# A one-core ViT block kernel: x loaded and turned one tile at a time, token weights centred on the way out of PSUM, gates in three groups

### What does this kernel compute?

```python
patches = patchify(x)                          # 64 x 16 x 768
h = layernorm(patches @ W.T + b) * ln_w + ln_b
# attention: L = 16 tokens, 12 heads of width 16
q, k, v = split(ln(h) @ Wqkv + bqkv, 3)
params  = (silu(h @ Wb1) @ Wb2).reshape(B, L, 12, 5)
inter   = tanh(sigmoid(p0) * sigmoid(p2) * cos(pi*tanh(p1) - pi*tanh(p3))) * temp
gate    = sigmoid(inter)
q_f, k_f = elu(q) + 1, elu(k) + 1
kv  = cumsum(k_f (x) v * (1 + gate));  z = cumsum(k_f)
out = ln(q_f . kv / (sum(q_f * z) + 1e-6), mn_w, mn_b)
h = layernorm(h + out @ Wproj + bproj)
# feed-forward with ternary weights and 8-bit activations
up, g = split(bitlinear(h, w_in, g_in), 2)
h = layernorm(h + bitlinear(silu(g) * up, w_out, g_out))
```

### What was edited?

x is loaded as eight units of 384 KB, one for each tile (eight images in all three channels, 96 partitions), through six slots; units six and seven wait for a slot. Each unit is reordered, turned and copied out by itself, and an embedding needs only its own unit. The token weights get a row sum from TensorE (a product with a column of -1), VectorE copies that column out, and ScalarE and VectorE take three chunks each out of PSUM already scaled and centred. The gates go in groups of two, three and three tiles. Some small loads change queues. The first run of filler matmuls has 13 instead of 18, filler in front of later calls 17 instead of 9, and the lists of calls of all engines have a new order.

```diff
-    GROUPS = (4, 4)
+    GROUPS = (2, 3, 3)
+    IPT = N_IMG // TILES
+    XP = IPT * CH * GRID
+    SLOTS = 6
...
-        xT = sb("xT", [P, HALVES, KC, TPH * P])
+        xT = sb("xT", [P, TILES, KC, P])
...
+        def evac_x(copy, t, u):
+            ins = copy(xT[:, t, u:KC:2, :].rearrange("p c (n a w) -> p c n a w", a=GRID, w=GRID),
+                       ps[:, u, 0:GRID * XP].rearrange("p (w n c a) -> p c n a w", w=GRID, c=CH, a=GRID))
...
+            def load_x(t):
+                src = x[IPT * t:IPT * (t + 1)].rearrange("n c (a b) w -> (n c a) (b w)", a=GRID)
+                if t >= SLOTS:
+                    sp.wait_ge(s["xo"], t - SLOTS + 1)
+                sp.dma_start(x_in[0:XP, t % SLOTS, :], src).then_inc(l_x[t], 16)
...
# ScalarE
-            def tokw_evac(i):
-                act.wait_ge(s["wT"], i + 1)
-                for k in range(2 * i, 2 * i + 2):
-                    a.activation(tokwT[:, k, :], ps[:, 5 + i, (k % 2) * D:(k % 2 + 1) * D], ACT.Identity,
-                                 accum_out=wsum[:, k:k + 1]).then_inc(s["w_copy"], 1)
+            def tokw_evac(k):
+                act.wait_ge(s["w_sum"], k // 2 * 2 + 2)
+                a.activation(tokwT[:, k, :], tokw_ps(k)[0], ACT.Identity,
+                             bias=wsum[:, k:k + 1], scale=float(D)).then_inc(s["wta"], 1)
...
# ScalarE's list, after, about the third group
+            gate_sin(1)
+            gate_tanh(2)
+            gate_end(1)
...
+            gate_params(2)
...
+            gate_sin(2)
+            xq_evac(0)
+            attn_square(2)
             v_evac(6)
+            o_square(4)
+            swish(0)
+            gate_end(2)
...
# VectorE
-            def centre_tokw(i):
-
-                for k in range(2 * i, 2 * i + 2):
-                    dve.wait_ge(s["w_copy"], k + 1)
-                    ins = v.tensor_scalar(tokwT[:, k, :], tokwT[:, k, :], float(D), wsum[:, k:k + 1], ALU.mult, ALU.subtract)
-                ins.then_inc(s["wT_evac"], 1)
+            def tokw_sums(i):
+                dve.wait_ge(s["wT"], i + 1)
+                for k in (2 * i, 2 * i + 1):
+                    v.tensor_copy(wsum[:, k:k + 1], tokw_ps(k)[1]).then_inc(s["w_sum"], 1)
+
+            def tokw_evac(k):
+                dve.wait_ge(s["w_sum"], k + 1)
+                v.tensor_scalar(tokwT[:, k, :], tokw_ps(k)[0], float(D), wsum[:, k:k + 1],
+                                ALU.mult, ALU.add).then_inc(s["wtd"], 1)
...
# TensorE
                 for wp in range(GRID):
-                    ins = m.transpose(ps[:, u, wp * P:(wp + 1) * P],
-                                      x_re[:, n % 2, (2 * wp + u) * P:(2 * wp + u + 1) * P], ident[:])
-                ins.then_inc(s["xt"], 1)
+                    ins = m.transpose(ps[:, u, wp * XP:(wp + 1) * XP],
+                                      x_re[0:XP, n % 2, (2 * wp + u) * P:(2 * wp + u + 1) * P], ident[0:XP, 0:XP])
+                ins.then_inc(s[("xt0", "xt1")[u]], 1)
...
+                    m.transpose(o[:, 0:P], wa, ident[:])
+                    m.matmul(o[:, P:D], wb, ident[:, 0:DR], start=True, stop=True)
+                    m.matmul(n, wa, cst[:, 0:1], start=True, stop=False)
+                    ins = m.matmul(n, wb, cst[:, 0:1], start=False, stop=True)
...
-            fill_in(3, 18)
+            fill_in(3, 13)
             pe.wait_ge(s["const"], 1)
+            x_turn(0, 0)
+            x_turn(0, 1)
...
-            turn_tokw(0)
-            x_turn(0, 0)
-            x_turn(0, 1)
-            turn_tokw(1)
-            turn_tokw(2)
-            fill_in(3, 2)
-            embed(0, 0, 2)
-            x_turn(1, 0, xe0=1)
-            x_turn(1, 1, xe1=1)
-            turn_rows()
-            embed(0, 2)
+            for i in range(3):
+                turn_tokw(i)
+            fill_in(2, 2)
+            embed(0)
```

More of the change, by code:

```diff
@@ L149, in vit_block @@
         l_tokw = [sem(f"l_tokw{i}") for i in range(2)]
-        l_x = [sem(f"l_x{n}") for n in range(UNITS)]
+        l_x = [sem(f"l_x{n}") for n in range(TILES)]
         l_tokb, l_tln, l_row, l_wq, l_wb, l_wp, l_win, l_wout, l_bproj, l_gain = (
@@ L208, in _ @@
             sp.dma_start(wr_b[DR:DR + 1, :], row(bqkv)).then_inc(l_wq, 16)
-            for n in range(3, UNITS):
+            for i, src in enumerate((ln_b, ln_w)):
+                sp.dma_start(ln_row[:, i * D:(i + 1) * D], row(src)).then_inc(l_row, 16)
+            for i, src in enumerate((mn_w, mn_b)):
+                dst = mn_row[:, i * P:(i + 1) * P].rearrange("o (r d) -> o r d", d=DH)
+                sp.dma_start(dst, src.partition_broadcast(P // DH).rearrange("(o r) d -> o r d", o=1)).then_inc(l_row, 16)
+            for n in range(3, TILES):
                 load_x(n)
@@ L349, in _ @@
             token_rstd(3)
+            fold_mn()
+            token_gain(4)
+            h_rstd(3)
+            token_rstd(4)
+            temperature_clip()
+            residual_bias(0)
+            h_rstd(4)
             residual_bias(1)
-            h_rstd(3)
+            token_gain(5)
             residual_bias(2)
[L353 to L356, removed]
             token_rstd(5)
+            token_gain(6)
+            token_rstd(6)
             h_rstd(5)
[L359 to L363, removed]
             token_gain(7)
@@ L366, in _ @@
             h_rstd(6)
+            head_rstd(0)
+            residual_bias(3)
             h_rstd(7)
+            quant_scales()
+            head_rstd(1)
+            block_roots(0)
+            head_rstd(2)
             residual_bias(4)
+            block_roots(1)
             residual_bias(5)
+            head_rstd(3)
             residual_bias(6)
[L371 to L378, removed]
             block_roots(2)
+            head_rstd(4)
             gain_mid(0)
-            head_rstd(4)
             mid_roots(0)
+            block_roots(3)
+            head_rstd(5)
+            head_rstd(6)
             gain_mid(1)
+            block_roots(4)
             mid_roots(1)
[L385 to L388, removed]
             gain_mid(2)
             mid_roots(2)
+            block_roots(5)
             head_rstd(7)
-            block_roots(5)
             gain_mid(3)
             block_roots(6)
+            residual_bias(7)
             mid_roots(3)
@@ L636, in last_square @@
                              accum_out=c(t, SS6)).then_inc(s["ss6"], 1)
+            x_evac(1, 0)
+            x_evac(2, 0)
             token_var(0)
-            x_evac(2, 0)
+            token_var(1)
+            x_evac(3, 0)
             scale_qk()
-            token_var(1)
+            scale_v()
+            row_v_evac()
+            h_evac(0)
+            token_var(2)
+            x_evac(4, 0)
             mnb_rows()
-            h_evac(0)
-            row_v_evac()
-            scale_v()
+            row_q_evac()
@@ L646, in _ @@
+            x_evac(5, 0)
+            v_evac(0)
             h_evac(1)
-            token_var(2)
-            row_q_evac()
-            x_evac(3, 0)
+            qk_exp(0)
+            v_evac(1)
             abs_win()
-            token_var(3)
-            x_evac(4, 0)
-            qk_exp(0)
             abs_wout()
             round_win()
-            v_evac(0)
-            x_evac(5, 0)
+            gate_tanh(0)
+            token_var(3)
             h_evac(2)
+            cast_win()
+            token_var(4)
@@ L677, in _ @@
+            token_var(5)
+            gate_end(0)
+            token_var(6)
+            h_evac(4)
+            cast_wout()
+            qk_exp(2)
+            token_var(7)
+            o_square(0)
+            qk_exp(3)
+            h_evac(5)
+            gate_tanh(1)
+            wout_evac()
             v_evac(3)
-            gate_end(0)
+            qk_exp(4)
+            o_square(1)
             h_evac(6)
-            cast_wout()
+            gate_params(1)
+            an_evac(0)
+            v_evac(4)
@@ L722, in _ @@
-            o_square(6)
-            z_evac(0)
-            mid_square(2)
[L725 to L729, removed]
+            quant_mid(0)
+            quant_in(3)
+            swish(2)
+            attn_square(4)
+            z_evac(0)
+            an_evac(5)
+            mid_square(1)
+            mid_square(2)
+            an_evac(6)
             last_square(0)
-            z_evac(1)
-            an_evac(6)
@@ L733, in _ @@
             attn_square(5)
             xq_evac(3)
+            o_square(7)
+            quant_mid(1)
             quant_in(4)
-            last_square(1)
             swish(3)
             xq_evac(4)
+            z_evac(1)
+            attn_square(6)
+            mid_square(3)
+            swish(4)
             quant_mid(2)
-            attn_square(6)
-            swish(4)
-            mid_square(3)
             an_evac(7)
+            last_square(1)
+            quant_in(5)
             z_evac(2)
-            quant_in(5)
+            xq_evac(5)
@@ L1108, in last_norm @@
                                 ALU.mult).then_inc(s["res_done"], 1)
+            x_order(1)
```

(251 more changed lines are left out.)

421 lines of the change are left out of this document (157 added, 264 removed).

### What did one profiled run look like?

How to read it: one execution, slowest core, us unless ns; L and a number is a source line. 1 busy time by engine, 2 the same in 40 slices (tenths; PEclk the granted TensorE clock), 3 DMA queues, 4 the chain that set the end, 5 groups by cost and what they waited for, 6 DMA issues and landing times. The chain is left out here.

```text
span 118.4 us, 4352 instructions
## 1 busy us (share of the span) xinstructions
PE 103.5 (87%) x1655; PEld 75.6 (64%) x1655; DVE 90.0 (76%) x307; ACT 87.9 (74%) x221; POOL 77.1 (65%) x110
## 2 busy tenths in 40 slices
PE   5999999999999999999999999897999976853620
PEld 2369976978985789867678775675872723412310
DVE  5239788656669657696987879899999999988641
ACT  0417144699878897979868899888999999978540
POOL 6840027257166559686888746999999997947321
PEclk9999999999999999999999999999999999999555
DMA  3999999930000000000000000000000001011112
GB/s 136 261 286 281 235 306 238 326 99 3 0 6 0 0 3 0 6 0 6 6 0 6 8 6 0 6 6 8 0 6 3 0 0 59 13 33 33 33 33 66
DMA packets 5385, 7.44 MB, mean 63 GB/s; under 512 B 819, under 2 KB 3893, under 8 KB 5366
## 3 DMA queue, kind: packets, MB, share of 16 engines
q1 hardware_dynamic: 5106, 6.59, 20.7%
q10 hardware_dynamic: 260, 0.59, 1.7%
HBM read 6.39 MB, written 0.79 MB: 61 GB/s over the span
## 5 line engine op out<-in xcount | busy, mean ns | idle before, releaser
L315 POOL TENSOR_TENSOR RO<-VO,neg_half 128x12 f32<-128x12 f32 x8 | 18.5, 2318 | 3.1 <-DVE VO L1035 3.1
L1379 PE MATMUL ps<-tokwT,xT 128*128 128x192 f32 x96 | 17.4, 329 | 0.0
L1379 PEld LDWEIGHTS ps<-tokwT,xT 128*128 128x128 f32 x96 | 15.5, 190 | 0.8 <-issue 0.3
L302 POOL TENSOR_TENSOR h<-st,half_pow 128x2 f32<-128x2 f32 x8 | 6.5, 817 | 10.6 <-DVE st L895 10.6
L297 POOL TENSOR_TENSOR st<-st,neg_half 128x1 f32<-128x1 f32 x8 | 5.2, 652 | 12.1 <-ACT junk L455 12.0
L1334 PE MATMUL ps<-fill 128*128 128x512 bf16 x29 | 9.9, 489 | 1.3 <-DVE fill L795 1.2
L328 POOL TENSOR_TENSOR x_in<-yf,gout_bc 128x512 f32<-128x512 f32 x8 | 10.4, 1300 | 0.8 <-DVE yf L1067 0.7
L1588 PE MATMUL ps<-ident,x_in 128*128 128x128 f32 x32 | 5.6, 301 | 4.8 <-ACT x_in L621 2.0
L320 POOL TENSOR_TENSOR st<-st,root_pow 128x3 f32<-128x3 f32 x8 | 7.2, 896 | 3.1 <-DVE st L1019 3.0
L1536 PEld LDWEIGHTS ps<-vaug,pT 32*32 32x32 f32 x768 | 7.4, 104 | 2.1 <-issue 1.5
L1536 PE MATMUL ps<-vaug,pT 32*32 32x17 f32 x768 | 8.1, 180 | 0.5 <-DVE vaug L995 0.2
(11 more groups left out here) (249 smaller groups left out, 332.0 us busy)
## 6 DMA issues: line engine op xcount, KB each, us to landing
x_in<-in_x_dram SPq DMA_DIRECT2D x6, 512.0 KB, 9.1
win_s<-in_L_ffn_w_in_dram SPq DMA_DIRECT2D x1, 768.0 KB, 11.5
out_dram<-y SPq DMA_DIRECT2D x8, 96.0 KB, 1.6
tokw_a<-in_L_tok_W_dram ACTq DMA_DIRECT2D x1, 384.0 KB, 2.9
wr_a<-in_L_attn_Wqkv_dram SPq DMA_DIRECT2D x1, 288.0 KB
wout_a<-in_L_ffn_w_out_dram SPq DMA_DIRECT2D x1, 256.0 KB, 12.0
gout_bc<-in_L_ffn_g_out_dram SPq DMA_DIRECT2D x1, 256.0 KB, 5.9
tokw_b<-in_L_tok_W_dram ACTq DMA_DIRECT2D x1, 192.0 KB, 6.3
```

Source lines behind the costliest of these rows:

```text
L302: g.tensor_tensor(h[:, t, D + 1:D + 3], c(t, VE2, 2), half_pow[:, 0:2], ALU.pow).then_inc(s["r2"], 1)
L315: g.tensor_tensor(RO[:, t % 2, :], VO[:, t % 2, :], neg_half[:], ALU.pow).then_inc(s["ro"], 1)
L1379: ins = m.matmul(ps[:, 2 + t % 2, 0:D], xT[:, g, k, o:o + P], tokwT[:, k, :], start=(k == 0), stop=(k == KC - 1))
```

### How fast was the old version?

| | before |
|---|---|
| median of 3 runs | 121.12 us (119.71 to 122.79) |
| profiled execution, own time | 120.11 us |
| its span | 118.4 us |
| TensorE matmul busy | 103.5 us (87%) |
| TensorE weight load busy | 75.6 us (64%) |
| VectorE busy | 90.0 us (76%) |
| ScalarE busy | 87.9 us (74%) |
| GpSimd busy | 77.1 us (65%) |
| mean granted TensorE clock | 0.961 of full |

### What was predicted before the run?

Engines bind in turn: first waiting for loads, TensorE about 10 to 60 us, VectorE and ScalarE from about 80 us. Head 2.5 us plus better use of gaps 1.5, less added work 1.5: 118.6 us, range 115.3 to 121.6.

### What happened to the run time?

Change in run time: +7.4%.

| | before | after |
|---|---|---|
| median | 121.62 us | 129.49 us |
| lowest to highest, 4 runs each | 119.71 to 122.79 | 128.69 to 129.74 |
| ratio, with 95% interval | 1 | 1.074 (1.061 to 1.088) |
| profiled execution, own time (span) | 120.11 (118.4) us | 129.57 (127.8) us |
| TensorE / its weight loads busy | 103.5 / 75.6 us | 108.9 / 83.1 us |

What follows compares the result with a forecast made beforehand.

Steps and rivals of the forecast that it cites:

- The first embedding 2.5 us sooner: Kernel head: a smaller first unit of x and no separate centring step bring its 15.9 us result about 2.5 us forward.
- the centring step that falls away: Token weights in the head: centring out of PSUM removes the step behind the copies, where VectorE sat idle 1.9 us.
- The first projection 4 us sooner, the last by less: Projections: fuller early tiles and a two-tile first gate group bring the first (64.4 us) some 4 us forward, the last less.
- The added work: Reorderings of x, third gate group, table loads: 1.4 us VectorE reordering, gates 1 us VectorE, 2 us ScalarE; 1.5 us on path.
- the three feared ones: ScalarE table loads of 1.28 us: at least one more, perhaps three, as group three's last tanh follows the first SiLU.
- The strongest way to the other side: Attention, tiles 5 to 7: three loads (3.8 us) and group-three gates eat the gain, 122.4 us; slower by over 2% 0.10.

### Why was the prediction wrong?

It said 118.6 us (115.3 to 121.6) and gave slower by over 2% a chance of 0.10. Measured were 129.49 us, a ratio of 1.074 (1.061 to 1.088).

The main cause is an idle gap of TensorE ahead of the token weights, and the low clock that followed it in the first 22 us. The changed kernel starts with 13 fillers (matmuls whose results nobody reads) instead of 18 and turns x first, and TensorE gets the token weights 2.5 us later than before (9.8 against 7.3 us), so TensorE has nothing to do from 7.1 us until 9.8 us; then it turns the six chunks of the token weights, with 24 one-column passes for the row sums among them. Its granted clock fell to 0.50 of full (1.2 GHz) at 11.2 us and stayed there until about 21.4 us, and the first tile's embedding was out at 22.8 us instead of 15.9. With 12 fillers in the gap the kernel took 124.7 us; with the old centring as well (ScalarE sums while it copies, VectorE centres, nothing on TensorE) it took 123.85 us and the first result came at 14.9 us. The old centring without the fillers gained nothing: 130.9 us. So the fillers alone took off 4.8 us with the row sums on TensorE and 7.0 us without; in the second pair the clock was low for only some 3 us in the head, and most of the loss came further back. Put into the kernel before, a gap of 2.5 us and the same row sums made it 131.2 us instead of 120.8, with the first result at 23.9 us; the row sums alone made it 126.0 us, and a gap of 1.5 us alone 122.05 us, within the noise. With both undone the ratio to the kernel before goes from 1.074 to 1.031 (1.022 to 1.040): 4.3 of the 7.4%, or 5.6 us by medians, come from this head. Between these two traces the first result, the last projection and the end differ by 7.9, 7.7 and 7.6 us: what the head lost was not made up later.

**The first embedding 2.5 us sooner.** This is the step that failed: it came 6.9 us later. Counted were the smaller first unit of x and the centring step that falls away. The sum put three things at nothing: that the first embedding also needs the token weights, which TensorE got at 9.8 us instead of 7.3 (the latter in the kernel before with fewer fillers, where it waited for them); that TensorE's time for each chunk went from 0.28 to 0.72 us; and that its clock could fall once the fillers no longer reach to the landing of the weights. With gap and row sums undone the first result was 1.0 us sooner than before, so even the good part was only 1.0 us of the 2.5. The centring out of PSUM was booked as pure gain, where the wait of VectorE for ScalarE (1.9 us) became a wait for TensorE's row sums (8.4 us, of which some 2 us passed before the weights had landed).

The Trainium skill, page "TensorE: Matmul & The Clock Gate", section "HAM oscillation — how this bites in real kernels", describes a kernel whose TensorE waits for a load and comes back at the lower clock. The trace agrees in part: after a wait of 2.64 us for the token weights TensorE came back at full clock, and the clock fell to 0.50 only 1.4 us later. By the same page, section "LDWEIGHTS (loading the stationary operand)", the time of a weight load goes by its columns; by its formula that is an estimated 107 ns for 128. The trace agrees with this: the row sums add 0.44 us to a chunk at full clock, which is 110 ns for each of four passes that stream one column.

**The first projection 4 us sooner, the last by less.** In the changed kernel they came 3.1 and 11.0 us later. The first half was right once the head was repaired: 59.5 us against 64.4. The last then came at 98.2 us against 94.9, later rather than sooner. The early start was lost between the first tile and the last, and with the head repaired the kernel is still 3.1% (2.2 to 4.0%) over the one before.

**The added work.** VectorE's busy time rose by 2.3 us (2.4 expected), and ScalarE's by 0.8, where 2 us of gates and at least one load of 1.28 us were expected, less six row-sum reads of some 0.19 us each. The table loads went from six to seven, since the tanh behind the first SiLU needed none; two of the three feared ones did not come. The Trainium skill, page "ScalarE: Activation LUTs", section "What ACT_TABLE_LOAD costs", gives about 1283 ns for the load, as the trace has it, and about 1380 ns more for a drain. No drain shows in this trace: the load at 79.49 us begins 0.03 us behind the copy before it, and the next operation starts at 80.78 us, 0.01 us behind the load. With the new table load taken out as well the ratio went from 1.031 to 1.024, within the intervals. The same kernel was to spare VectorE 1.0 us of reordering, but its copies of three quarters of a unit took 938 ns against 770 for a whole one, and the reordering rose from 6.1 to 7.0 us. So it is not shown whether the added work makes up the rest.

**The strongest way to the other side.** The case against the forecast, three table loads and late gates that end at 122.4 us, named the right side and the wrong place. There is one extra load, of 1.28 us, and a kernel with the two gate groups of before but with the gap and the row sums was as slow (131.2 us).

What stays open: why the token weights land later (moving the small loads back to their old queues left it at 9.8 us, and the kernel at 130.3 us); why TensorE stands still in the midst of its small attention products for longer in some programs; and how much of the last 3% is the new order and how much the added work. With the old centring and the gap kept, the first result came only 1.7 us later than with the fillers (16.6 against 14.9 us), yet the kernel took 130.9 us, and its trace has such stalls of 1.13, 0.76 and 1.45 us and two more falls of the clock, at 75 and 89 us; whether the early gap led to them is not shown.

### What carries over to other kernels?

Fillers ahead of the first real product are part of the schedule: when a diff takes some away or puts a wait behind them, work out from the landing time of the load how long TensorE will be idle, and price what follows at half clock too. A product with one column is not cheap on TensorE, as each pass pays for its weight load; moving a row sum there from an idle ScalarE costs time on the engine that everything waits for (the kernel before with these sums alone took 126.0 us instead of 120.8). And an earlier first tile need not move the last one: with the head repaired the first result came 1.0 us sooner than before and the last projection 3.3 us later, while a late first tile was not made up.

### What did the runs show of the hardware?

The gap and the row sums together did far more to the first result than a shorter gap and the row sums each did apart. In the kernel before, the row sums alone put the first result off by 2.2 us at full clock, a gap of 1.5 us by nothing, and both (with a gap of 2.5 us) by 8.0 us. After a gap alone of 1.9 us the clock was low for under 4 us; with the row sums behind a gap of 2.6 or 2.5 us it was low for 10 us in one kernel and 17 us in another. A gap of 2.5 us without the row sums was not run, so the share of each is open. One execution fell to half clock at 13.6 us with fillers in the gap and the row sums behind them.

A clock that falls early is not always the end of it. Two programs that differ in nothing but 12 fillers at the start had 0.9 us (with them) and 3.3 us (without) of stalls in the small attention products, 60 us later, and the second one's clock fell twice more there. The end moved by 7 us where the first result had moved by 1.7. A third program, with the fillers and one table load less, had 3.6 us of such stalls, so the fillers do not decide them.

A smaller copy is not always a shorter one. VectorE's copy that reorders x took 770 ns in the mean for 96x1024 values, and 938 ns for 96x768, the same reordering over three of four blocks. Why is not shown.
